# Four record sums of a group gathered in PSUM at columns from registers, and one 260-column add

## What was changed

Before its four matmuls, TensorE zeroes 260 columns of the bank with a matmul by a zero row. The four matmuls then accumulate, each at the 65 columns of its slot's block counted from the block of the group's first slot (0 to 3, from registers), so that slots of the same block add up in PSUM. VectorE adds the 260 columns once, into four neighbouring blocks of `acc`. VectorE loads one block register for a group where it loaded four (in the tail, ten registers for a pair of groups where it loaded sixteen); TensorE loads four block registers more. In the schedule each block has at least one slot in each chunk, so that a slot's block is its predecessor's or the next one.

```diff
--- before.py
+++ after.py
@@ -64,7 +64,7 @@
 REC_AT = tuple(FIRST[c] + c * SWIN for c in range(K))
 RT = REC_AT[-1] + CHUNKS[-1] + SWIN
 SR = 2
-DS0 = 2 * U
+DS0 = 2
 I0 = 24
 SW = 4
 TW = -(-(-(-E // P)) // W)
@@ -186,8 +186,9 @@
         jrow = sb("jrow", [NB, J2])[:, :]
         qsel = jrow[96:97, 0:NI * R].bitcast(I32)
         tile_of_slot = jrow[0:1, :].bitcast(I32)
-        tail_plan = jrow[32:33, 0:PAIRS * 4 * U].bitcast(I32)
-        assert SG % 2 == 0 and PAIRS * 4 * U <= J2
+        PLANNED = 2 * U + 2
+        tail_plan = jrow[32:33, 0:PAIRS * PLANNED].bitcast(I32)
+        assert SG % 2 == 0 and PAIRS * PLANNED <= J2
 
         KT = NT + SWIN
         at_ = 2 * U * P
@@ -244,7 +245,7 @@
         viol = sb("viol", [NP, 3])
         viol_row = sb("viol_row", [1, NP])
         flag = sb("flag", [1, 1], I32)
-        edge_col = sb("edge_col", [NB, 4, K])
+        edge_col = sb("edge_col", [NB, 3, K])
         edge_coli = sb("edge_coli", [NB, 3, K], I32)
         tile_col = sb("tile_col", [NB, 4, K])
         tend = sb("tend", [NB, K])
@@ -364,6 +365,13 @@
                 row[0:1, bass.ds(j0, U)], engines=[eng.engine], min_val=0, max_val=top,
                 skip_runtime_bounds_check_because="the schedule clamps it to this range")[1]
 
+        def block_columns(at, u):
+
+            if u == 0:
+                return slice(0, ACC)
+            step = nc.s_assert_within(at[u] - at[0], 0, u, skip_runtime_bounds_check_because="a slot's block is its predecessor's or the next one")
+            return bass.ds(step * ACC, ACC)
+
         def rounds(eng, body):
 
             body(0, True, False)
@@ -988,11 +996,13 @@
 
                 n = s * SG + m
                 at = four(pe, slot_row, n * U, SR * SWIN - 1)
+                to = four(pe, blk[0], n * U, NB)
                 pe.wait_ge(soh_ready, n + 1)
                 pe.sem_inc(pe_tick, 1)
+                nc.tensor.matmul(e_bank[m % 2][:, 0:U * ACC], ones_h[0:1, :], before_h[0:1, 0:1].broadcast_to([1, U * ACC]), start=True, stop=False)
                 for u in range(U):
-                    ins = nc.tensor.matmul(e_bank[m % 2][:, u * ACC:(u + 1) * ACC], e_oh[m % 2][:, u, :],
-                                           srec[:, bass.ds(at[u], 1), 0:ACC].rearrange("p a c -> p (a c)"), start=True, stop=True)
+                    ins = nc.tensor.matmul(e_bank[m % 2][:, block_columns(to, u)], e_oh[m % 2][:, u, :],
+                                           srec[:, bass.ds(at[u], 1), 0:ACC].rearrange("p a c -> p (a c)"), start=False, stop=u == U - 1)
                 ins.then_inc(ssum_ready, 1)
 
             def edges(i, first, last, gathered=True, next_gathered=True, s=None):
@@ -1033,7 +1043,7 @@
                 for m in range(SG):
                     sum_records(s, m)
 
-            pe.wait_ge(dve_s, DS0 + NS * SG * U)
+            pe.wait_ge(dve_s, DS0 + NS * SG)
             nc.tensor.matmul(pb[7][:, 0:D], ones[0:1, :], bn2r[:, :], start=True, stop=True).then_inc(b1_ready, 1)
 
             def fill(n):
@@ -1176,16 +1186,14 @@
 
             def tile_ranges(n_chunks):
 
-                start, end, above, some = (edge_col[:, m, 0:n_chunks] for m in range(4))
-                own.link(nc.vector.tensor_scalar(above, end, float(P - 1), None, ALU.add))
-                own.link(nc.vector.tensor_tensor(some, end, start, ALU.is_gt))
-                own.wait()
+                end, above = (edge_col[:, m, 0:n_chunks] for m in (1, 2))
+                own.step(nc.vector.tensor_scalar(above, end, float(P - 1), None, ALU.add))
                 own.step(nc.vector.tensor_copy(edge_coli[:, :, 0:n_chunks], edge_col[:, 0:3, 0:n_chunks]))
                 own.step(nc.vector.tensor_scalar(edge_coli[:, :, 0:n_chunks], edge_coli[:, :, 0:n_chunks], 7, None, ALU.arith_shift_right))
                 own.step(nc.vector.tensor_copy(tile_col[:, 0:3, 0:n_chunks], edge_coli[:, :, 0:n_chunks]))
                 first, last, over, tiles = (tile_col[:, m, 0:n_chunks] for m in range(4))
                 own.step(nc.vector.tensor_tensor(tiles, over, first, ALU.subtract))
-                return nc.vector.tensor_tensor(tiles, tiles, some, ALU.mult)
+                return nc.vector.tensor_scalar(tiles, tiles, 1.0, None, ALU.max)
 
             def slack_of(n_chunks, scale):
 
@@ -1302,9 +1310,9 @@
                 own.step(nc.vector.reduce_sum(sums_, entry.rearrange("p (v u) -> p v u", u=U), axis=AX))
                 own.step(nc.vector.tensor_scalar(qsel, sums_, float(NB), None, ALU.mult))
                 dve.sem_inc(qsel_ready, 1)
-                plan, n0 = tail_plan.rearrange("p (q k e) -> p q k e", k=2, e=2 * U), TAIL * SG * U
-                own.link(nc.vector.tensor_copy(plan[:, :, 0, :], slot_row[:, n0 + 2 * U:n0 + 2 * U + PAIRS * 2 * U].rearrange("p (q e) -> p q e", e=2 * U)))
-                own.step(nc.vector.tensor_copy(plan[:, :, 1, :], blk[0][:, n0:n0 + PAIRS * 2 * U].rearrange("p (q e) -> p q e", e=2 * U)))
+                plan, n0 = tail_plan.rearrange("p (q e) -> p q e", e=PLANNED), TAIL * SG * U
+                own.link(nc.vector.tensor_copy(plan[:, :, 0:2 * U], slot_row[:, n0 + 2 * U:n0 + 2 * U + PAIRS * 2 * U].rearrange("p (q e) -> p q e", e=2 * U)))
+                own.step(nc.vector.tensor_copy(plan[:, :, 2 * U:PLANNED], blk[0][:, n0:n0 + PAIRS * 2 * U].rearrange("p (q k e) -> p q k e", k=2, e=U)[:, :, :, 0]))
                 dve.sem_inc(src_sched_done, 1)
 
 
@@ -1389,6 +1397,17 @@
                 chain.wait(added)
                 add_step(acc, at, pb[3], ACC, 3).then_inc(acc_done, 1)
 
+            def first_block(n):
+
+                return nc.values_load_multi_w_load_instructions(
+                    blk[0][0:1, bass.ds(n * U, 1)], engines=[dve.engine], min_val=0, max_val=NB,
+                    skip_runtime_bounds_check_because="the schedule clamps it to this range")[1][0]
+
+            def add_blocks(at, bank):
+
+                to = acc[:, bass.ds(at, U), :].rearrange("p a c -> p (a c)")
+                return nc.vector.tensor_tensor(to, to, bank[:, 0:U * ACC], ALU.add)
+
             def record_one_hot(s, m, at, u):
 
                 col = bass.ds((s * SG + m) * U + u, 1)
@@ -1406,17 +1425,15 @@
                     dve.wait_ge(ld_srec, 16 * (s1 + 1))
                     dve.sem_inc(dve_tick, 1)
                 if adds:
-                    at = four(dve, blk[0], (n - 1) * U, NB)
+                    at = first_block(n - 1)
                     if behind is not None:
                         dve.wait_ge(acc_done, behind)
                         dve.sem_inc(dve_tick, 1)
                     dve.wait_ge(ssum_ready, n)
                     dve.sem_inc(dve_tick, 1)
+                    dve.wait_ge(dve_s, DS0 + n - 1)
+                    add_blocks(at, e_bank[(m - 1) % 2]).then_inc(dve_s, 1)
                 for u in range(U):
-                    if adds:
-                        dve.wait_ge(dve_s, DS0 + (n - 1) * U + u)
-                        ins = add_step(acc, at, e_bank[(m - 1) % 2], ACC, u)
-                        ins.then_inc(dve_s, 1)
                     if ahead:
                         record_one_hot(s1, m1, at1, u)
 
@@ -1424,34 +1441,33 @@
 
 
                 vals = nc.values_load_multi_w_load_instructions(
-                    tail_plan[0:1, bass.ds(q * (4 * U), 4 * U)], engines=[dve.engine], min_val=0, max_val=NB,
+                    tail_plan[0:1, bass.ds(q * PLANNED, PLANNED)], engines=[dve.engine], min_val=0, max_val=NB,
                     skip_runtime_bounds_check_because="the schedule clamps it to this range")[1]
                 slots = [nc.s_assert_within(v, 0, SR * SWIN - 1, skip_runtime_bounds_check_because="a slot's tile is one of the two windows loaded") for v in vals[0:2 * U]]
-                return slots, vals[2 * U:4 * U]
+                return slots, vals[2 * U:PLANNED]
 
             def tail_step(s, m, at, at1):
 
 
                 n = s * SG + m
                 s1, m1 = (s, m + 1) if m < SG - 1 else (s + 1, 0)
-                if at1 and m1 == 0:
+                if m1 == 0:
                     dve.wait_ge(ld_srec, 16 * (s1 + 1))
                     dve.sem_inc(dve_tick, 1)
                 dve.wait_ge(ssum_ready, n)
                 dve.sem_inc(dve_tick, 1)
+                dve.wait_ge(dve_s, DS0 + n - 1)
+                add_blocks(at, e_bank[(m - 1) % 2]).then_inc(dve_s, 1)
                 for u in range(U):
-                    dve.wait_ge(dve_s, DS0 + (n - 1) * U + u)
-                    add_step(acc, at, e_bank[(m - 1) % 2], ACC, u).then_inc(dve_s, 1)
-                    if at1:
-                        record_one_hot(s1, m1, at1, u)
+                    record_one_hot(s1, m1, at1, u)
 
             def tail_pairs(s, last):
 
                 for k in range(SG // 2 - last):
                     slots, blocks = planned((s - TAIL) * (SG // 2) + k)
-                    tail_step(s, 2 * k + 1, blocks[0:U], slots[0:U])
+                    tail_step(s, 2 * k + 1, blocks[0], slots[0:U])
```

(13 more changed lines are left out.)

## The computation

```python
past, future = (edge_index[0], edge_index[1])
x_p = x[past]
x_f = x[future]
flow_fwd = jnp.concatenate([x_f, x_p, edge_attr], axis=1)
flow_bwd = jnp.concatenate([x_p, x_f, edge_attr], axis=1)
flow_total_in = jnp.concatenate([flow_fwd, flow_bwd], axis=0)
flow_processed = _mlp(flow_total_in, Wf1, bf1, Wf2, bf2)
dest = jnp.concatenate([future, past], axis=0)
flow_total = jax.ops.segment_sum(flow_processed, dest, num_segments=x.shape[0])
return _mlp(flow_total, Wn1, bn1, Wn2, bn2)
...
h = jnp.maximum(_layernorm(x, axis=-1), 0.0)
x = x + _L0_gnn_ref(h, edge_index, edge_attr_16, ...)
h = jnp.maximum(_layernorm(x, axis=-1), 0.0)
x = x + _L1_gnn_ref(h, edge_index)
```

## The kernel as it stood

| | |
|---|---|
| median of 3 runs | 9472.23 us (9467.91 to 9487.58) |
| profiled execution | 9475.01 us, span 9473.4 us |
| TensorE busy (matmul / weight load) | 5419.5 us (57%) / 4736.4 us (50%) |
| VectorE busy | 3960.3 us (42%), 17428 instructions |
| ScalarE busy | 1489.6 us (16%) |
| GpSimd busy | 4684.8 us (49%) |
| mean granted TensorE clock | 0.569 |
| VectorE adds into `acc`, 65 columns | 3648 of 220 ns, 801.7 us |

### Profiler output for the unedited kernel

How to read it: one execution, slowest core, us unless ns; L and a number is a source line. 1 busy time by engine, 2 the same in 40 slices (tenths; PEclk the granted TensorE clock), 3 DMA queues, 4 the chain that set the end, 5 groups by cost and what they waited for, 6 DMA issues and landing times. The chain is left out here.

```text
span 9473.4 us, 144195 instructions
## 1 busy us (share of the span) xinstructions
PE 5419.5 (57%) x26385; PEld 4736.4 (50%) x26388; DVE 3960.3 (42%) x17428; ACT 1489.6 (16%) x4983; POOL 4684.8 (49%) x4832
## 2 busy tenths in 40 slices
PE   2655566666667667767776676866403433433335
PEld 2545455555556556666665565756303333333335
DVE  5333333444444444444444444666303333333334
ACT  1222222222222222222222222300100000000000
POOL 2555555555555555555555555300375466465561
PEclk8656555666665665555555656755655555555555
DMA  5000001111111111111111111122100000000000
GB/s 122 19 19 19 19 19 28 27 27 27 25 27 29 24 27 27 27 27 27 27 27 27 27 27 27 25 49 47 19 12 9 8 11 11 9 11 10 9 12 9
DMA packets 512339, 231.50 MB, mean 24 GB/s; under 512 B 409038, under 2 KB 486829, under 8 KB 511430
## 3 DMA queue, kind: packets, MB, share of 16 engines
q0 software_dynamic: 153824, 119.45, 6.5%
q1 hardware_dynamic: 357782, 93.26, 5.0%
q10 hardware_dynamic: 624, 17.76, 0.5%
HBM read 168.33 MB, written 81.31 MB: 26 GB/s over the span
## 5 line engine op out<-in xcount | busy, mean ns | idle before, releaser
L654 POOL DMA_INDIRECT records<-rec,pos x1664 | 1655.8, 995 | 2407.4 <-DVE pos L1366 1850.3
L686 POOL DMA_INDIRECT ring<-h_rows,ring x1568 | 1496.0, 954 | 1613.2 <-DMA h_rows<-ring 600.6
L644 POOL DMA_INDIRECT ring<-h_rows,sidx x1568 | 1522.2, 971 | 514.1 <-issue 477.2
L1351 DVE TENSOR_TENSOR acc<-acc,bank 128x65 f32 x3648 | 801.7, 220 | 1595.2 <-issue 891.5
L951 PE MATMUL bank<-wdst,ring 96*128 96x128 f32 x3328 | 1090.9, 431 | 462.4 <-ACT ring L747 442.1
L951 PEld LDWEIGHTS bank<-wdst,ring 96*128 96x128 f32 x3328 | 890.5, 327 | 488.2 <-issue 488.1
L952 PE MATMUL bank<-wsrc,cmb 113*128 113x128 f32 x3328 | 1039.1, 415 | 0.0
L1351 DVE TENSOR_TENSOR xs<-xs,bank 128x32 f32 x1984 | 368.0, 185 | 1559.6 <-issue 1076.3
L1091 PE MATMUL bank<-ring,oht 128*128 x1984 | 473.6, 403 | 896.6 <-DVE oht L1547 497.8
L1091 PE MATMUL bank<-ring,ohd 128*128 x1984 | 473.6, 403 | 873.4 <-DVE ohd L1547 602.7
L927 PE MATMUL bank<-oht,h 128*96 128x128 bf16 x1664 | 283.1, 314 | 1125.7 <-ACT oht L738 1072.8
(11 more groups left out here) (237 smaller groups left out, 7591.6 us busy)
## 6 DMA issues: line engine op xcount, KB each, us to landing
ring<-records SPq DMA_DIRECT2D x124, 536.0 KB
cmb<-by_d_ea SPq DMA_DIRECT2D x1664, 8.0 KB
records<-rec,pos POOLq DMA_INDIRECT x1664
ring<-h_rows,sidx POOLq DMA_INDIRECT x1568
ring<-h_rows,ring POOLq DMA_INDIRECT x1568
by_d_ea<-in_ea ACTq DMA_DIRECT2D x8, 1579.0 KB, 18.5
h_rows<-h SPq DMA_DIRECT2D x1, 2496.0 KB, 18.5
records<-tail_rec SPq DMA_DIRECT2D x4, 536.0 KB
```

Source lines behind the costliest of these rows:

```text
L644: nc.gpsimd.indirect_dma_start(out=hring[:, m * W + r * U + u, :], out_offset=None, in_=h3_rows, in_offset=bass.IndirectOffsetOnAxis(ap=si ...
L654: nc.gpsimd.indirect_dma_start(out=records, out_offset=bass.IndirectOffsetOnAxis(ap=pos[:, r, u:u + 1].bitcast(U32), axis=0), in_=rec[:, r ...
L686: nc.gpsimd.indirect_dma_start(out=h2g[:, t % (RING * W), :], out_offset=None, in_=h2_rows, in_offset=bass.IndirectOffsetOnAxis(ap=dst_til ...
L1351: return nc.vector.tensor_tensor(to, to, src[:, u * width:(u + 1) * width], ALU.add)
```

## Expected

The prediction took gathering to pace some 296 of 320 rounds, so the change would act only in the last 24 rounds and the tail: 9472 + 12 - 48, about 9436 us, range 9340 to 9640.

## On the chip

Change in run time: +0.26%.

The kernel became slightly slower: 9502.89 us median (9495.99 to 9513.26, 13 runs) against 9482.36 us (9463.47 to 9487.58, 13 runs), ratio 1.0026 with a 95% interval of 1.0017 to 1.0034 (the ratio on record; the two medians alone give 1.0022). 9436 us had been forecast. The profiled execution has a span of 9510.4 us (before 9473.4), VectorE is busy for 3707.5 us (before 3960.3) and TensorE for 5526.2 us of matmuls (before 5419.5).

The account below looks back on a forecast made before the run.

Parts of the forecast that it names:

- TensorE's cost in the tail: In the tail's 88 pairs, TensorE's groups grow from 1.96 to about 2.4 us; a pair takes 4.9 us: -48 us.
- VectorE's plan load: In the tail, ten register loads a pair instead of 16 save VectorE 0.5 us.
- VectorE's adds: In the tail, two adds of about 0.43 us replace eight at 0.22 us: -0.9 us a pair.
- The last rounds without gathers: In the last 24 rounds TensorE, 78% busy, may lose 0.5 us each: +12 us.
- The rounds with gathers: Some 296 of 320 rounds are paced by gathering; VectorE's saving is spare, TensorE's added 1 us fits: no change.
- The way to the other side: TensorE paces all 320 rounds, 1 us more, tail wins nothing: about 9790 us, a third 9580; slower by over 0.2%: 0.40.

## Looking back

### Why the prediction was wrong

**The main cause of the measured outcome.** VectorE's half of the change (one 260-column add and fewer register loads) did save time: with it alone, and TensorE's work as before, the kernel took 9391.93 us, ratio 0.9916, some 80 us less. TensorE's half cost more than that, and most of the cost is its register work. With the block loads and register columns added, but no zero matmul, the ratio was 1.0020 (9487.95 us), already 1.04% up; with the zero matmul but fixed columns it was 0.9952 (9426.60 us), 0.36% up. Together they came to 1.0026, not to the sum of both: in the tail, the stretch of records behind the edge rounds, the zero matmul hides in time that TensorE's sequencer (the part that runs its register instructions) takes anyway (512.3 us without it, 512.6 with it).

**The step that failed: TensorE's cost in the tail.** The tail goes by pairs of groups (a group is four record slots: four one-hots and adds on VectorE, four sums on TensorE). I said that two groups on TensorE would grow from 1.96 to about 2.4 us each, and that a pair would take 4.9 instead of 5.47 us, 48 us less in all. The matmuls grew to 2.28 us, close to that. But the groups came every 2.71 us, or 3.1 for one in four, since two register loads of 503 ns and the column arithmetic are run one after another by the sequencer, which then has no time left over before the next group. A pair took 5.64 us on average, and the tail shrank by 5.4 us, not 48. (Before the change the average was 5.70 us; the one pair from which I read 5.47 was a short one.) I had added up the register work as 1 us on TensorE for the rounds, and then left it out of the tail, as if it ran behind the matmuls there. It does while there is one load: with the zero matmul and fixed columns, groups followed after 2.21 us without idle time. With VectorE's half alone a pair took 4.90 us, my number, but by luck: TensorE there waited for VectorE (61 times, 75.6 us in all between 6250 and 6550 us), while I had taken TensorE's own work to set the pace.

**VectorE's plan load.** I expected ten registers instead of sixteen to take 0.5 us less. The load of sixteen took 1.10 us and that of ten 1.07 us, and every second one 2.30 us, so on average it took longer. This term was wrong, but in the whole change it did not count: with the ten words placed every 16 words all loads but the first took 1.06 to 1.08 us, and the kernel was as slow (ratio 1.0025). Whether it would count with VectorE's half alone, where VectorE sits idle for such a load, was not tried.

**VectorE's adds.** The add of 260 columns took 0.43 us, as estimated. Four adds at 0.22 us had been spread between the one-hots; that saving is in the 70 us that the tail loses when VectorE's half is there alone.

**The last rounds without gathers.** I expected TensorE to lose 0.5 us in each of 24, 12 us. Gathers are issued four rounds ahead, so 28 rounds ran without them; from the first to the last of their position sums (VectorE's first work of a round) it took 22.3 us more, 0.8 us each, and 27 of the 28 position sums waited for TensorE's counting matmul. The mechanism was right and the size too small. TensorE had also less room than I took: the 11.2 us a round and 78% that I read came from a stretch with gathers in it, and without them a round of before took 10.1 us with TensorE busy for 85%. Over the last 33 position sums, 21.9 us longer in all, the runs give -8.6 us to VectorE's half (340.1 against 348.7 us); to that the zero matmul alone adds 11.4 and the register work alone 20.6, and both 30.5. How much of this is longer work and how much the clock is open: the mean granted clock of the rounds without gathers was 0.71 before and 0.64 after, and 0.75 with VectorE's half alone, 0.72 with either part of TensorE's half added to it.

**The rounds with gathers.** I expected no change, since the pace is set by GpSimd's gathers. Up to the first of the last 33 position sums the profiled execution took 15.7 us more, 3.3 of them before the first round with record sums; that leaves 0.04 us for each of 287 rounds, though each had a zero matmul and a register load more on TensorE. So the step held in the main. The other runs reached the same position sum at 5800.0 us (VectorE's half alone), 5802.2 (with the zero matmul), 5808.3 (with the register work) and 5812.0 (the whole change, plan 16 words apart), against 5806.2 before and 5821.9 with the whole change. That a small part of TensorE's added work comes through would fit this order, but it is not shown: the two kernels with all of the change's TensorE work, at 5812.0 and 5821.9 us, lie 9.9 us apart.

**The way to the other side.** I named a TensorE that paces all 320 rounds with nothing won in the tail, at 9580 to 9790 us. The second half of this came close to true (5.4 us won), the first did not happen. Slower came from a gain of the tail that did not arrive, beside a loss in the last rounds that was there.

### What to carry to other kernels

Before work is moved to an engine, count the instructions that its sequencer has to run by itself (register loads, address arithmetic), not only the time of its matmuls. Here the sequencer needed 2.71 us a group for them, the semaphores and the issue of the matmuls, where the matmuls took 2.28, so the sequencer set the pace, and the profile showed it as idle time before the zero matmul that ends with "issue". A change with two halves on two engines is best measured by halves; here one half was worth -0.84% and the other +1.1%, and the sum, +0.26%, hid both.

### What was not expected of the hardware

- The time of VectorE's register load in the tail followed from where its words lie more than from their number: sixteen in 1.10 us, ten in 1.07 or, for every second of the packed rows of ten, 2.30 us. Spaced 16 words apart all ten-word loads but the first took 1.06 to 1.08 us.
- The load of four registers on TensorE took 333 ns in the tail before and 332 ns in the run with the zero matmul and fixed columns, but each of two took 503 ns where a group loads slots and blocks (in the whole change and in the run with the register work alone). Why the first became slower as well was not tried.
- In the two rounds with gathers shown above, ScalarE's waiting activation started 1.6 to 1.8 us after GpSimd's last gather was issued, in one of them 2.95 us after the matmul that was waited for had ended (3009.49 and 3012.44 us). In the kernel before, a counting matmul that ended at 3009.79 us has its semaphore's update in the trace at 3016.10, behind the landing of the round's last gather at 3015.61. The traces show that this holds, not why. The Trainium skill says in "DMA: Bandwidth & Descriptors", section "Why a DMA increments its semaphore by 16 and not by 1", that with SWDGE (here the gathers that GpSimd issues) all 16 DMA engines post an increment, whatever the transfer's shape; whether these posts delay the other engines' semaphores no run here shows.
